# Four graph layers on one core: destination rows gathered into their stage's own ring and normalised again in the gated unit; some late layer norms moved to VectorE

### What does this kernel compute?

```python
edge_index = jnp.stack([src, dst])
h = jnp.maximum(_layernorm(x, axis=-1), 0.0)
x = x + cheb(h, edge_index, W1_0, W1_1, b1, W2_0, W2_1, b2)   # relu(h W0 - segsum(norm h[src]) W1 + b), twice
h = jnp.maximum(_layernorm(x, axis=-1), 0.0)
x = x + gru(h, W_msg, b_msg, w_ih, w_hh, ..., src, dst)       # messages = segsum(h[src] W_msg + b)
#   r, z = sigmoid(...); n = tanh(i_n + r * h_n)
#   out = gamma * layernorm((1 - z) * n + z * h) + beta + messages
h = jnp.maximum(_layernorm(x, axis=-1), 0.0)
x = x + film(h, src, dst, edge_type_4, W_rel, film_rel, h_bias, loop_w)  # per-edge gamma * m + beta, segsum, + h loop_w
h = jnp.maximum(_layernorm(x, axis=-1), 0.0)
x = x + conv(h, edge_index, W_neigh, b_neigh, W_self, b_self)  # segsum(h[src]) W_neigh + h W_self + b
```

### Which lines change?

Stage `fetch` goes. `d0a` gathers the rows of `x` by itself into its own ring of seven buffers, as soon as `s0a` has normed the block that lay there (`ring_before`), and stores them to `d_x0` from there. `d0b` no longer stores its normed rows; it copies each block's inverse deviation and shift into two small tables (`remember`), and the gated unit loads `d_x1` as `h` and norms it in place on ScalarE. In the third phase the first four positions of the film stage go ahead of the weight loads, and seven node positions go with the first five film positions. The Relu of both node layers moves from the norm's application to the copy out of PSUM as well, and every second norm of the last layer whose application falls between the starts of `s3` and `totals5` is applied on VectorE.

```diff
@@ RowStage @@
     def x_free(self, eng, b):
+        if b < self.e.DX and self.ring_before is not None:
+            last = max(k for k in range(self.ring_before.count) if k % self.e.DX == b)
+            self.ring_before.norm_ready.wait(eng, last + 1)
...
-        def store_normed(b):
-            self.normed.wait(sp, b + 1)
-            sp.dma_start(slot_rows(self.normed_out, b, self.rows), e.hn[0:self.rows, b % e.DH]).then_inc(self.normed_stored.of(b), 16)
...
+        def remember(b):
+            self.ln2.shift_ready.wait(dve, b + 1)
+            at = slice(b * TPB, (b + 1) * TPB)
+            nc.vector.tensor_copy(self.remember[0][0:self.rows, at], self.ln2.part(self.ln2.m.rstd, b)[:, 0])
+            nc.vector.tensor_copy(self.remember[1][0:self.rows, at], self.ln2.part(self.ln2.m.shift, b)[:, 0])
...
@@ apply2, in RowStage.scalar @@
                 self.summed.wait(act, b - e.DH + 1)
-                self.normed_stored.wait(act, b - e.DH)
...
-class Fetch(Stage):
...
@@ Gru.scalar @@
+        def apply(i):
+            b = self.d(i)
+            if b is not None:
+                self.h_loaded.wait(act, i)
+                h = self.h[0:SIDE, i % self.HD]
+                for t in range(TPB):
+                    k = b * TPB + t
+                    last = nc.scalar.activation(h[:, t], h[:, t], ACT.Relu, bias=c.d_shift[0:SIDE, k:k + 1], scale=c.d_rstd[0:SIDE, k:k + 1])
+                last.then_inc(s["applied"], 1)
...
-        return [(6, reset), (6, keep), (3, lift_sums), (3, lift), (7, candidate), (10, scale)]
+        return [(6, reset), (6, keep), (3, lift_sums), (3, lift), (7, candidate), (10, scale), (1, apply)]
...
@@ Gru.tensor, turn @@
-            self.h_loaded.wait(pe, i)
+            if self.d(i) is None:
+                self.h_loaded.wait(pe, i)
+            else:
+                pe.wait_ge(s["applied"], self.d(i) + 1)
...
@@ LastNodes.vector @@
+        def apply(k, b):
+            if (k, b) in self.on_dve:
+                if b >= self.DN:
+                    dve.wait_ge(self.turned[k], b - self.DN + 1)
+                self.lns[k].shift_ready.wait(dve, self.lns[k].nth(b))
+                x, out = self.x(k, b), self.hn[k][:, b % self.DN]
+                for t in range(TPB):
+                    last = nc.vector.tensor_scalar(out[:, t], x[:, t], self.lns[k].column(self.lns[k].m.rstd, b, t),
+                                                   self.lns[k].column(self.lns[k].m.shift, b, t), ALU.mult, ALU.add)
+                last.then_inc(self.by_dve[k], 1)
...
-        return order
+        return order + [(5 + 6 * k, lambda b, k=k: apply(k, b)) for k in range(2)]
...
-            nc.scalar.activation(self.hT[k][:, b % self.DH], self.p_t[:, :], ACT.Copy).then_inc(self.hT_ready[k], 1)
+            nc.scalar.activation(self.hT[k][:, b % self.DH], self.p_t[:, :], ACT.Relu).then_inc(self.hT_ready[k], 1)
...
@@ first_phase @@
-        st["fetch"] = Fetch(w, c, D, x, dram.d_x0, e.xr[:, 2:5])
...
-        st["d0a"] = RowStage(w, c, e, "d0a", SIDE, D, before=st["s0a"], source=dram.d_x0, source_ready=st["fetch"].kept.wait,
-                             sums=c.msg, update=W["W1_0"], bias=B["b1"], relu=True, out=dram.d_h1)
+        st["d0a"] = RowStage(w, c, e, "d0a", SIDE, D, before=st["s0a"], ring_before=st["s0a"],
+                             fetch=(x, lambda i: c.side_row[0:SIDE, i:i + 1]), keep=dram.d_x0, sums=c.msg, update=W["W1_0"], bias=B["b1"], relu=True, out=dram.d_h1)
...
@@ second_phase @@
-        st["g"] = Gru(w, c, items, (dram.n_h2, dram.n_x1, dram.n_x2), (dram.d_h2, dram.d_x1, dram.d_x2),
+        st["g"] = Gru(w, c, items, (dram.n_h2, dram.n_x1, dram.n_x2), (dram.d_x1, dram.d_x1, dram.d_x2),
...
@@ third_phase @@
-        each = {"weights": 0, "f": 4, "totals4": 8, "d2": 3, "s3": 5, "totals5": 8, "d3": 5}
-        edge = [(name, len(places(name, st[name])), each[name], None) for name in ("weights", "f", "totals4", "d2", "s3", "totals5", "d3")]
+        each = {"f": 4, "totals4": 8, "d2": 3, "s3": 5, "totals5": 8, "d3": 5}
+        edge = [("f", 4, None, 0.75), ("weights", 1, None, 0), ("f", 1, None, 4), ("f", len(places("f", st["f"])) - 5, each["f"], None)]
+        edge += [(name, len(places(name, st[name])), each[name], None) for name in ("totals4", "d2", "s3", "totals5", "d3")]
         plan = woven(edge, len(places("n", st["n"])), "n", "totals5")
+        stretch = [i for name, i in plan[plan.index(("s3", 0)):plan.index(("totals5", 0))] if name == "n"]
+        st["n"].on_dve = {(1, i - 11) for i in stretch if i % 2 == 1 and 0 <= i - 11 < N}
```

More of the change, by code:

```diff
@@ L287, in __init__ @@
                  norm=True, extra=None, sums=None, update=None, bias=None, relu=False, out=None,
-                 message=None, message_scale=None, message_bias=None, message_out=None, total=None, normed_out=None, scatter=None,
-                 scatter_after=None, power=False, source_ready=None, scales=None):
+                 message=None, message_scale=None, message_bias=None, message_out=None, total=None, scatter=None,
+                 scatter_after=None, power=False, source_ready=None, scales=None, ring_before=None,
+                 remember=None):
         self.w, self.c, self.e, self.rows, self.count, self.nc = w, c, e, rows, count, w.nc
@@ L294, in __init__ @@
         self.message, self.message_scale, self.message_bias, self.message_out = message, message_scale, message_bias, message_out
-        self.total, self.normed_out, self.scatter, self.scatter_after, self.power = total, normed_out, scatter, scatter_after, power
-        self.source_ready, self.scales = source_ready, scales
+        self.total, self.scatter, self.scatter_after, self.power = total, scatter, scatter_after, power
+        self.source_ready, self.scales, self.ring_before, self.remember = source_ready, scales, ring_before, remember
         self.updates = update is not None or sums is not None
@@ L324, in __init__ @@
             self.normed, self.summed = e.tally("normed", count), e.tally("summed", count)
-            self.normed_stored = e.landing("normed_stored", e.DH, count)
         self.banks = 1 if self.updates or e.p_y is None else 2
@@ L366, in finished @@
             self.kept.wait_all(eng, self.count)
-        if self.total is not None:
-            self.normed_stored.wait_all(eng, self.count)
     def input_ready(self, eng, b):
@@ L387, in load @@
                 self.source_ready(sp, b)
-            elif b == 0 and self.before is not None:
+            elif b == 0 and self.before is not None and self.ring_before is None:
                 self.before.finished(sp)
@@ L401, in load_window @@
         def load_window(b):
-            if b == 0 and self.source_ready is not None and self.before is not None:
+            if b == 0 and self.ring_before is not None:
                 self.before.finished(sp)
@@ L430, in sync @@
             steps.append((self.first, keep))
-        if self.total is not None:
-            steps.append((self.mult_lag + 4, store_normed))
         return steps + [(self.mult_lag + 2, store)]
@@ L442, in bring @@
             else:
-                if b == 0 and self.before is not None:
+                if b == 0 and self.before is not None and self.ring_before is None:
                     self.before.finished(pool)
@@ L544, in vector @@
             return [(m + 1, finish), (m + 2, inverse2), (m + 1, statistics2), (m + 2, shifts2), (m + 1, parts2), (m + 1, spreads2),
-                    (m + 1, variance2)]
+                    (m + 1, variance2), (m + 2, remember)]
         steps = []
@@ L1592, in __init__ @@
             w.landing("g_h", self.HD), w.landing("g_x", self.XD), w.landing("g_window", self.WD), w.landing("g_stored", self.YD))
-        names = ("turned", "hT", "gate_r", "gate_n", "gate_z", "r", "z", "u", "v", "n", "d", "e", "back", "zn", "weighted", "biased", "y",
+        names = ("applied", "turned", "hT", "gate_r", "gate_n", "gate_z", "r", "z", "u", "v", "n", "d", "e", "back", "zn", "weighted", "biased", "y",
                  "summed", "tT", "tR", "with_sums")
@@ L2099, in __init__ @@
         self.layers = (("loop_w", "h_bias"), ("W_self", "b_last"))
+        self.by_dve = [w.sem(f"n_by_dve{k}") for k in range(2)]
+        self.on_dve = set()
         self.last_lag = 16
@@ L2160, in lift @@
                 act.wait_ge(self.multiplied[k], b - self.DH + 1)
-            nc.scalar.activation(self.hT[k][:, b % self.DH], self.p_t[:, :], ACT.Copy).then_inc(self.hT_ready[k], 1)
+            nc.scalar.activation(self.hT[k][:, b % self.DH], self.p_t[:, :], ACT.Relu).then_inc(self.hT_ready[k], 1)
         def apply(k, b):
+            if (k, b) in self.on_dve:
+                return
             self.ready(act, k, b)
@@ L2175, in turn @@
         def turn(k, b):
-            pe.wait_ge(self.norm_ready[k], b + 1)
+            apart = sum((k, n) in self.on_dve for n in range(b + 1))
+            if (k, b) in self.on_dve:
+                pe.wait_ge(self.by_dve[k], apart)
+            else:
```

(16 more changed lines are left out.)

### What does the profiler show before the change?

How to read it: one execution, slowest core, us unless ns; L and a number is a source line. 1 busy time by engine, 2 the same in 40 slices (tenths; PEclk the granted TensorE clock), 3 DMA queues, 4 the chain that set the end, 5 groups by cost and what they waited for, 6 DMA issues and landing times. The chain is left out here.

```text
span 2789.6 us, 51944 instructions
## 1 busy us (share of the span) xinstructions
PE 2292.2 (82%) x14788; PEld 1871.1 (67%) x14940; DVE 2134.0 (76%) x8343; ACT 1798.3 (64%) x4538; POOL 1240.4 (44%) x1193
## 2 busy tenths in 40 slices
PE   5667877888899588999999998199999998877663
PEld 1356666777789456667777665188999988766663
DVE  9778877674567289998888999488888878887541
ACT  1278887885587477665555666256666668899741
POOL 7767777717500488221111222565444000265176
PEclk8879997998999699999999999599999999999887
DMA  4477768988999655554444443344544339854672
GB/s 122 128 204 214 228 183 240 300 267 253 276 281 294 179 150 169 168 165 126 140 137 136 132 152 114 118 116 122 144 130 131 110 99 283 245 163 137 177 199 67
DMA packets 626103, 488.22 MB, mean 175 GB/s; under 512 B 51242, under 2 KB 514597, under 8 KB 625812
## 3 DMA queue, kind: packets, MB, share of 16 engines
q1 hardware_dynamic: 593044, 453.29, 54.8%
q0 software_dynamic: 32768, 31.53, 5.0%
HBM read 291.59 MB, written 213.95 MB: 181 GB/s over the span
## 5 line engine op out<-in xcount | busy, mean ns | idle before, releaser
L234 POOL TENSOR_TENSOR b_g_ln_rstd<-b_g_ln_var,minus_half 128x4 f32<-128x4 f32 x126 | 155.0, 1230 | 490.0 <-DVE b_g_ln_var L218 490.0
L246 ACT ACTIVATE c_n_hn<-c_n_x,c_n_ln_shift,c_n_ln_rstd 128x128 f32<-128x128 f32 x784 | 326.5, 512 | 0.0
L447 POOL DMA_INDIRECT c_arena<-d_x,at_src x100 | 99.9, 999 | 306.5 <-DMA c_arena<-s_x 280.9
L1794 ACT ACTIVATE b_g_zn<-b_p_y,b_g_ln_rstd 128x128 f32<-128x128 f32 x504 | 144.1, 372 | 102.3 <-POOL b_g_ln_rstd L234 102.2
L447 POOL DMA_INDIRECT b_e_x<-d_x,at_src x100 | 112.0, 1120 | 214.0 <-DMA b_e_x<-s_x 186.6
L1853 PE MATMUL b_p_y<-b_center,b_g_eT 128*128 128x128 f32 x1008 | 198.1, 278 | 6.8 <-DVE b_g_eT L1691 6.8
L1854 PE MATMUL b_p_y<-b_center,b_g_nT 128*128 128x128 f32 x1008 | 195.3, 276 | 0.0
L2181 PE MATMUL c_n_t<-ident,c_n_hn 128*128 128x128 f32 x784 | 120.5, 277 | 91.0 <-ACT c_n_hn L246 47.6
L1775 ACT ACTIVATE b_g_zT<-b_p_z,g_all 128x512 f32<-128x512 f32 x126 | 85.2, 676 | 143.1 <-PE b_p_z L1837 75.2
L2075 PE MATMUL c_p_f<-c_w_w_film,c_arena 128*128 128x256 f32 x800 | 176.8, 379 | 0.0
L1853 PEld LDWEIGHTS b_p_y<-b_center,b_g_eT 128*128 128x128 f32 x1008 | 152.1, 189 | 32.9 <-DVE b_g_eT L1691 29.3
(11 more groups left out here) (283 smaller groups left out, 7441.8 us busy)
## 6 DMA issues: line engine op xcount, KB each, us to landing
n_x<-a_n_y SPq DMA_DIRECT2D x98, 256.0 KB, 5.1
n_h<-a_n_h SPq DMA_DIRECT2D x98, 256.0 KB
b_g_h<-n_h SPq DMA_DIRECT2D x98, 256.0 KB, 3.1
b_g_x<-n_x SPq DMA_DIRECT2D x98, 256.0 KB, 3.5
n_x<-b_g_y SPq DMA_DIRECT2D x98, 256.0 KB, 2.0
c_n_x<-n_x SPq DMA_DIRECT2D x98, 256.0 KB, 3.3
a_n_x<-in_x SPq DMA_DIRECT2D x97, 256.0 KB, 4.8
out<-c_n_y SPq DMA_DIRECT2D x97, 256.0 KB, 3.7
```

Of the source, the lines that this page charges most:

```text
L234: self.nc.gpsimd.tensor_tensor(self.part(self.m.rstd, b)[:, 0], self.part(self.m.var, b)[:, 0], minus_half[0:self.rows, :], ALU.pow).then_ ...
L246: last = self.nc.scalar.activation(out[:, t], x[:, t], ACT.Relu, bias=self.column(self.m.shift, b, t), scale=self.column(self.m.rstd, b, t))
L447: nc.gpsimd.indirect_dma_start(out=self.x(b)[:, t], out_offset=None, in_=table, in_offset=bass.IndirectOffsetOnAxis(ap=column(b * TPB + t) ...
L1794: last = nc.scalar.activation(self.zn[0:n, i % self.GD, t], self.p_y[i % 2][0:n, t * P:(t + 1) * P], ACT.Copy, scale=self.ln.m.rstd[0:n, i ...
```

### How long did it take before?

| | before |
|---|---|
| time, median of 3 runs (lowest to highest) | 2791.93 us (2789.8 to 2795.35) |
| profiled execution: its own time / its span | 2791.35 us / 2789.6 us |
| mean granted TensorE clock | 0.937 |
| busy: PE / DVE / ACT / POOL | 2292.2 / 2134.0 / 1798.3 / 1240.4 us |
| moved by DMA | 488.22 MB, mean 175 GB/s |
| `a_e_x<-d_x` (rows of `d0a` loaded back) | 28 transfers of 224 KB, 5.6 us to landing |
| `d_h<-a_e_hn` (normed rows of `d0b` stored) | 28 transfers of 224 KB, 5.2 us to landing |
| `b_g_h<-d_h` (the same, loaded in the gated unit) | 28 transfers of 224 KB, 3.5 us to landing |

### What was expected?

The prediction took nearly full transfers to bound the first phase's destination stages, TensorE the gated unit and ScalarE the last message stage. It summed -4 - 9 + 4 - 5 - 15 = -29 us to 2763 us, range 2742 to 2786.

### Did it help?

The edit saved 1.0% of the run time.

The changed kernel takes 2764.8 us, the median of 4 runs (2763.07 to 2770.84), against 2793.6 us before in the same session. The ratio is 0.990 with a 95% interval of 0.9877 to 0.9922: 28.8 us by the medians, 1.0% faster. The profiled execution took 2763.74 us, with a span of 2762.0 us at a mean granted clock of 0.94. The queues moved 475.37 MB, 12.85 MB less than before.

A forecast was written before the change was run, and what follows sets the result against it.

The forecast's parts named there:

- second norm of the destination rows no longer stored: First phase, 800 to 900 us: dropping the 6.4 MB store, worth 22 us at most, gains 4 us beside TensorE 97% busy.
- that norm applied on ScalarE in the gated unit: Second phase: 112 more applications at 486 ns, 54 us in all, fall mostly into ScalarE's idle time; 4 us charged.
- destination rows gathered into their own ring: First phase, 500 to 600 us: dropping the 6.4 MB reload gains 9 us, with TensorE 82% busy and the gather kept.
- third phase's plan, for its start: Start of third phase: film loads ahead of the weights, where TensorE stands still for 25 us, gain 5 us.
- layer norms on VectorE: Last message stage: norms moved off ScalarE take the limit from 162 to about 145 us, a gain of 15 us.
- forecast of 12 to 18 norms: Last message stage: 12 to 18 norms, 50 to 70 applications at 594 ns, leave ScalarE: 30 to 42 us.
- The step that failed: First phase: transfers nearly full (DMA share 1.06), so the 6.4 MB not reloaded are worth 22 us at most; 9 taken.
- The strongest way to end slower: Gated unit: applications queue ahead of sigmoids TensorE's banks wait for, all 54 us on the path, 2813 us; slower by over 0.2%: 0.08.

### Why was the prediction right in its sum and wrong in several of its reasons?

The kernel became 28.8 us faster, to 2764.8 us; forecast were 29 us and 2763 us. What each part did:

| part | forecast, us | measured, us |
|---|---|---|
| second norm of the destination rows no longer stored | -4 | none measurable: with this and the next put back together the kernel takes 2764.5 us |
| that norm applied on ScalarE in the gated unit | +4 | 0: the phase takes 817.0 us before, 817.1 after, 816.9 with the store put back |
| destination rows gathered into their own ring | -9 | -7.6 (2772.4 us with the stage put back) |
| third phase's plan, for its start | -5 | -4.0 by medians (2768.8 us with the old plan), not firm and not at the start |
| layer norms on VectorE | -15 | -13.2 (2778.0 us with them given back) |

**The main cause**, with nearly half of the gain, is that ScalarE had been the limit of the last message stage, and that 64 of its layer norm applications went to VectorE. Before the change ScalarE was busy 192.5 of the 197 us from that stage's first gather (2418 us) to its last message store (2615 us), and idle in the 4 us behind them:

```profile
2418.00:2619.00 201.00, 144.51 (x1127) 132.22 (x1142) 146.69 (x758) 192.54 (x511) 99.94 (x100) 0.99 0.50 149
```

With the 64 applications alone given back to ScalarE the kernel took 2778.0 us, 13.2 us more, and the message stores took 142.8 us where the changed kernel needs 128.6. The chain of waits inside that stage shows the same. Before the change, 2450 to 2590 us, and after, 2440 to 2565 us:

```profile
by line: ACT c_n_hn L246 33.6%; ACT c_arena L246 20.7%; issue 13.7%; ACT c_n_hT L2161 11.5%; ACT c_arena L589 8.9%; ACT c_arena L583 2.2%; ACT c_n_ln_root L224 1.8%; ACT c_e_ln_root L224 1.3%; PE c_n_y L2192 1.3%; DVE c_n_ln_stats L194 1.1%
```

```profile
by line: ACT c_n_hn L246 22.1%; ACT c_arena L246 18.3%; issue 13.8%; ACT c_n_hT L2156 13.1%; ACT c_arena L589 6.3%; PE c_n_y L2193 5.3%; ACT c_arena L583 4.6%; DVE c_n_ln_stats L194 2.5%; PE c_n_t L2182 1.9%; DVE c_n_y L2137 1.7%; DVE c_n_x
```

The share of the node norms (`c_n_hn`) fell from 33.6 to 22.1%, and a row of TensorE (`c_n_y`) rose from 1.3 to 5.3%. The forecast of 12 to 18 norms was met by 16. Its price was not: it counted 594 ns for each application, the mean duration, 38 us for 64. ScalarE's busy time fell by 24.8 us, 388 ns each (1837.7 to 1812.9 us over the whole execution), because the durations on a full ScalarE overlap; the row of the kernel before says so too, with 87.4 us of busy time for 200 applications, or 437 ns each, at a mean of 594.

That the forecast of 15 us came near 13.2 is in part luck. It took VectorE, at about 145 of 165 us, as the next limit, and so did not use its 38 us. But VectorE did not become the limit: in the 184 us of the changed stage it was busy 158 us and ScalarE 165, and the chain after the change is still mostly ScalarE's (its rows shown add up to 64%, 80% before). Of the 25 us taken from ScalarE some 10 turned into waiting of ScalarE (idle 18.6 of 184 us, against 8.4 of 199 with the norms given back); why just so many is not shown.

The Trainium skill, page "ScalarE: Activation LUTs", section "What ACT_TABLE_LOAD costs", gives 280 ns + 0.833 ns per element with a column as bias, 93 ns more for a second column operand, and an overlap of about 93 ns back to back. An estimate from that page is 480 ns of duration and 387 ns of occupation for 128 elements. This case's trace agrees: 483 ns is the median duration of the applications in the third phase before, and 388 ns is what one took from ScalarE; only in the full stretch the mean duration is longer, 594 ns.

**The step that failed** is the reason given in the first phase: that the transfers were nearly full there (share 1.06) and that the 6.4 MB not loaded again were worth time for their bytes. The size was near (9 forecast, 7.6 measured), the cause another, so its nearness is luck. All direct transfers of this kernel go through SyncE's one queue in program order. In the kernel before, the stores of the gathered blocks stood in it among the last stores of the source stage `s0a` and ahead of the first loads of the destination stage `d0a`, and waited for GpSimd's gathers, which come one block every 5.2 us (147 us for 28 blocks). `d0a`'s first load of its message window came 49.0 us after the first gather before and 38.2 us after the change, and the phase did not catch up: from that load to the gated unit's first gather it took 469.8 us before and 468.9 after. With nothing loaded again, and only the store placed earlier so that this load stands behind eight blocks as before, the kernel took 2772.6 us, the same as with the whole stage put back (2772.4 us), and the gated unit began 517.0 us after the first gather where it was 516.9. The DMA share from 500 to 600 us was 0.88 in the one and 0.99 in the other. The bytes were worth no more than the runs' spread. A full share was taken for a limit, where the queue's own waits had a row with the reason: 15.7 us at that store, from 400 to 480 us.

For the second norm's store the same error was smaller. The forecast took 4 us from a wait of 3.4 us in 100, and none was found: with the store put back, the time from `d0a`'s first window load to the gated unit's first gather was 468.8 us, against 468.9 without it. This term and the 4 us charged in the gated unit were both nothing and cancelled in the sum, which is luck too.

**The gated unit.** There the forecast took the added 54 us of ScalarE as idle time used, by ScalarE's 60% beside a full TensorE, and charged 4 us for safety. It cost nothing. The 112 applications added 39.2 us to ScalarE's busy time over the whole execution (1812.9 us for 1773.7 without them), 350 ns each and not the 486 ns that the forecast took from a mean duration in the first phase. ScalarE's waits for TensorE's gate bank shrank instead, from 88.9 to 64.7 us over the 337 us of that stretch (the sum of the two rows of each). Here is the wait view, before and then after:

```profile
ACT b_g_zT L1775 <- PE b_p_z L1839: 56.9, 24, 2.4
ACT b_g_zT L1775 <- PE b_p_z L1837: 32.0, 31, 1.9
```

```profile
ACT b_g_zT L1753 <- PE b_p_z L1820: 34.3, 24, 2.1
ACT b_g_zT L1753 <- PE b_p_z L1818: 30.4, 29, 1.9
```

The strongest way to end slower, all 54 us on the path, needed TensorE to wait for ScalarE there, and TensorE was busy 336.2 of 337 us after the change and 336.3 before.

**The start of the third phase.** The forecast gave 5 us to film loads issued ahead of the weights. From the second phase's last node store to the first film product it takes 67.4 us before, 67.0 after and 66.3 us with the old plan in the changed kernel: the loads' order gave nothing. With the old plan the whole kernel took 2768.8 us, 4.0 us more, which is not firm. By the traces what there is comes from node blocks placed in the start and the film stretch rather than between the film stage and the last message stage; that stretch takes 186.2 us with the old plan and 179.8 us with the new one. Which engine makes a node block cheaper in the one stretch than in the other was not tried.

The parts measured one by one add up to 13.2 + 7.6 + 4.0 + 0 = 24.8 us of the 28.8. The traces place another 1.9 us ahead of the first destination gather; the start of that gather differs by up to 6.8 us between runs. Taken by the ratios to the kernel before on the same chip, the same parts are about 15, 12, 6 and 1 us, 35 in all. So each size is firm to some 4 us only, and of the four kernels that measure them only the one with the norms given back has an interval clear of the changed kernel's. That the store in the queue counts rests on the landmarks more than on the times.

### What carries over to other kernels?

Price an operation moved off a full engine by busy time over count, not by its mean duration: on the full ScalarE here 388 to 437 ns against 594. Even that can overstate the gain: 24.8 us taken from ScalarE gave 13 to 14 us. When all transfers go through one queue in program order, put no store there that waits for a slower engine's gather ahead of loads that others need: look at the queue's own waits before the DMA share, since here kernels with shares of 0.99 and 0.88 took the same time. Work added to an engine that was 60% busy beside a full one was free here: 112 applications, 0 us, with TensorE busy 336 of 337 us before and after.

### What did the runs show of the hardware?

- The layer norm's application on a 128x128 tile took 64 x 388 ns = 24.8 us from ScalarE. VectorE's busy time rose by 14.3 us, 224 ns each. VectorE's mean duration for it was 356 ns and its busy time over count 284 ns (15.9 us for 56).
- The mean duration of ScalarE's applications was longer where it was fuller: 575 ns in the last message stage before (busy 98%), 517 ns after (90%), and 487 ns in the first phase (80%), all on 128-element rows.
- A gather of four indirect transfers cost GpSimd 5.2 to 5.4 us a block (146.1 to 151.2 us for 28) in every variant but the one with the later store, whether it wrote to a ring of three or of seven.
- With the store of the separate stage two positions later, each reload behind its own store, in one queue, waited 2.6 us (72.9 us for 28), and the kernel was 20 us slower than with the store at its old place; the gathers also ended 25 us later, so the 20 us are not the reloads' alone. The Trainium skill, page "DMA: Bandwidth & Descriptors", section "Two DMAs through the same engine are not ordered", says that the issuing engine has to wait for the first transfer's semaphore before it issues one that depends on it. This wait is that one, and it stands in the queue ahead of every later transfer.
